# An attention and expert kernel on one core: passes in front of scatters, a new prologue, two more weight buffers, split rows

## The chip, the cores and the metric

One core of a Trainium2 chip runs the whole program. The metric is the device time in microseconds (us) of one execution; lower is better. The kernel before took 1269.19 us in the median of three runs (1267.43 to 1273.99).

## The reference

The input is x, 16 sequences of 256 tokens with 256 features, 4096 tokens in all. Two residual stages follow each other:

```
x = x + layernorm(attn(layernorm(x)))
x = x + layernorm(ffn(layernorm(x)))
```

Attention has 16 heads of 128 features; its weights come as codes times block scales. The ffn is a mixture of 64 experts: softmax gate, the best 3 of 8 groups of experts, the best 6 experts in them for each token. Each expert has room for 96 rows:

```
slot = flat * C + jnp.minimum(pos, C - 1)
buf = jnp.zeros((E * C, H), x.dtype).at[slot].set(x[tok]).reshape(E, C, H)
out = jnp.einsum('ecm,ehm->ech', jax.nn.silu(g) * u, Wd).reshape(E * C, H)
y = jnp.sum(yk * topk_w[..., None].astype(yk.dtype), axis=1)
return (y + shared).reshape(B, S, H)
```

So tokens beyond an expert's 96 places all fall on its last place, where the last one written stays. A shared expert of 352 features is added for every token.

## The kernel before, in words

The work goes through five stages.

**Prologue.** The tokens are cut into 8 batches (bp) of 512. SP's queue loads two bias tensors and the gate (L941 to L943), then x of batch 0 and the first weights. VectorE takes the statistics of batch 0 in bn_stats and a Newton iteration (`stats`), ScalarE normalises its four tiles (`normal`, L447), and `turn` transposes it: four TensorE transposes of one half into one bank, ScalarE writes the high float16 part (L512), VectorE the low part (L514), and then the same bank takes the other half. Meanwhile GpSimd multiplies weight codes by scales (L603), ScalarE and VectorE split them into high and low parts (L607, L611); the string PROLOGUE sets how these pieces mix with those of x on each engine. Then TensorE projects Q and K of the first head (L1153) and three tiles of V (L1168), which share one bank: each waits for the low part of the one before (L1595).

**Attention.** A loop of 256 units (batch, head, half), two to a head. ORDER lists what each engine does in a unit, and PLACE gives background pieces (the statistics, the gate and the scatters of earlier batches) a unit and a position on each engine. For each batch, `post_jobs` adds the residual, normalises into RT, computes the gate, picks the experts, and ranks the tokens (L791 to L817), which gives `ix`, the row in BUF for each of a token's six experts. An RT row has 321 columns: 256 features, 64 expert weights, the token's number. Then 24 `scatter`s on GpSimd's queue (L833), each an indirect DMA of 128 rows to BUF in DRAM.

**The end of attention.** The scatters of batch 6 wait for the last output projection (`wo`), and scatters named in REST wait for the progress (`saf`) of the shared expert, which runs now: up pieces U (L1246, 12 matmuls), down pieces D (L1280, 36 matmuls) on TensorE, with `act_silu` L1468, `act_high` L1476 and `act_down` L1488 on ScalarE, `dve_af` L1653 and `dve_low` L1660 on VectorE. The statistics, the turn, the gate and the ranks of batch 7 stand between them in the order that TAIL_ORDER writes out; U3 to U10 and D0, D1 stand ahead of the ranks on TensorE. The 24 scatters of batch 7 follow `ix` of that batch, with a gather of 64 tokens (L876) behind the 14th of them. SP's queue loads expert weights into a ring of NRING = 18 buffers made from memory that is free by then, waits for all scatters, and loads BUF's rows of the first six experts (L1017).

**Experts.** Per expert: turn its 96 rows (L1306), up (L1321, L1325), down (L1338), scale by the rows' weight column, and add into Y in DRAM by an indirect DMA with accumulation on GpSimd's queue (L1104), which waits for the one two experts before. ScalarE's queue loads the rows of the expert six ahead (L1523). Some pieces of the shared expert and the overflow's matrices (INTO) stand between experts.

**End.** The sums in Y are loaded, joined with the shared part, normalised and stored.

Of the kernel before, what the change touches and what calls it, by code (L numbers as in the profile page):

```python
# [49 lines left out]
NRING = 18  # L50
# [68 lines left out]
PROLOGUE = {"act": "wxwwxwxww", "dve": "xxxxxxxxxxxxxxxxxwxwxwwww"}  # L119
# [65 lines left out]
REST = {(6, 4): 3, (6, 8): 4, (6, 12): 5, (6, 16): 6, (6, 20): 7, (7, 3): 11, (7, 6): 12, (7, 9): 13, (7, 12): 14, (7, 15): 15, (7, 18): 16, (7, 21): 17}  # L185
# [33 lines left out]
def build(nc, x, wc, wsc, wo_c, wo_s, bqkv, bo, gateT, sguT, sdT, ewT, ewd, out):  # L219
    ctx = ExitStack()  # L220
    with ctx:
# [47 lines left out]
        bo1 = sb("bo1", [128, D])  # L269
        unused = sb("unused", [128, 512], F16)  # L270
        bqk = sb("bqk", [128, 3, NH])
# [26 lines left out]
        Sx = sb("Sx", [128, 4, E])  # L298
        Tm = sb("Tm", [128, 4, E + 2])
# [6 lines left out]
        Tr = sb("Tr", [128, 4, E + 2])  # L306
# [5 lines left out]
        C1 = sb("C1", [128, 4, E])  # L312
# [7 lines left out]
        zrow = sb("zrow", [128, ROW])  # L320

# [36 lines left out]
        def flat(a, dims):  # L358
# [4 lines left out]
                 10: SCf[:, 0:1216], 15: RT[:, 0, :, :].rearrange("p t c -> p (t c)")[:, 0:1216], 16: HW[3], 17: HW[4]}  # L363
# [6 lines left out]
        EG[14], ED[14] = flat(PT[:, :, :, :, :, :], "p b l t c q -> p (b l t c q)")[:, 0:704], Af[:, 512:1024]  # L370
        assert len(EG) == NRING and at[0] <= 16384 and 5 * 1216 <= LATE * 1024
# [6 lines left out]
        names = ("c0 cg cd gt S e r rs pn ph pld plp pv oh ol wo q ql k kl v vh vl xc po wm wh wl "  # L378
                 "lf lc tx th lt lh lp xr fo hd bi yi dd lb sw swh swl sg ssl saf sah sal sdn sy et ebt eg esl eac eo eow wix ec ez wt wtc wtl ids oth otl ep fv fq fa fp fd fs fn fb fx fy").split()
# [59 lines left out]
        def normal(ch, which, at, dst, src, waits=()):  # L439
# [95 lines left out]
        def x_jobs(bp):  # L535
# [14 lines left out]
            if bp:  # L550
# [90 lines left out]
        def post_jobs(bp):  # L641
# [18 lines left out]
            if last:  # L660
                PO.step("dve", END, lambda e: e.memset(LB[0:E, D:D + E], 1.0), [(s["wo"], NU)])
                PO.step("dve", END, lambda e: e.memset(LB[0:E, D + E:ROW], FAR))
# [1138 lines left out]
```

## Time and profile before

| what | us |
|---|---|
| median of three runs | 1269.19 |
| the profiled execution | 1274.76 |
| its span, first to last instruction | 1273.0 |
| TensorE busy | 1172.6 (92%) |
| VectorE busy | 944.5 (74%) |
| ScalarE busy | 870.5 (68%) |
| GpSimd busy | 658.2 (52%) |

Times in the rows below count from the start of the span. PE is TensorE's matmuls, PEld its weight loads, DVE VectorE, ACT ScalarE, POOL GpSimd, SP SyncE; a q behind the name means the engine's queue of DMA issues. L1246 is a line of the kernel. The chain of work that ended last is followed back from the last instruction, at each step to what released it; "issue" in it is time in which an engine waited for nothing that the profile shows. The granted clock over the whole span was 0.983.

### The profile page before, as it was taken

What the parts mean: (1) busy time and instruction counts of PE and PEld (TensorE: products, weight loads), DVE (VectorE), ACT (ScalarE), POOL (GpSimd) and SP (SyncE); (2) the same over time, 40 slices, a digit from 0 to 9 for tenths busy, and PEclk for the clock granted to TensorE, in tenths of its full rate; (3) what the DMA queues carried; (4) which work ended last, traced back from release to release, by engine and by line L of the source; (5) the groups of instructions that cost most, each with busy time, mean ns of one, the idle gap of its engine ahead of it and who ended that gap; (6) DMA issues with size and microseconds to landing.
All of it is one profiled execution on the core that took longest, in us unless ns stands there. A gap on an engine that the chain in (4) does not pass through costs nothing.

```text
span 1273.0 us, 25022 instructions
## 1 busy us (share of the span) xinstructions
PE 1172.6 (92%) x7360; PEld 828.3 (65%) x7360; DVE 944.5 (74%) x2773; ACT 870.5 (68%) x2327; POOL 658.2 (52%) x742
## 2 busy tenths in 40 slices
PE   4899999999999999999999999999979697999985
PEld 2466666766776676676667667666635476878864
DVE  4887688789889889979988997887855244344536
ACT  3999779878877887887888788788724332333424
POOL 4564333336654655654665565466454523444546
PEclk9999999999999999999999999999979899999998
DMA  7686677767876765565566466456428289898667
GB/s 271 161 206 144 115 135 152 166 144 179 189 183 134 121 120 104 107 122 103 101 106 110 89 105 133 77 97 110 85 58 255 78 223 223 221 256 225 132 185 250
DMA packets 402184, 190.02 MB, mean 149 GB/s; under 512 B 319312, under 2 KB 386358, under 8 KB 402048
## 3 DMA queue, kind: packets, MB, share of 16 engines
q1 hardware_dynamic: 375968, 166.38, 57.9%
q0 software_dynamic: 16416, 11.70, 5.2%
q10 hardware_dynamic: 9664, 10.30, 2.8%
q8 instruction: 63, 1.03, 0.3%
q14 instruction: 73, 0.60, 0.2%
HBM read 75.32 MB, written 64.69 MB: 110 GB/s over the span
## 4 chain that ended last, share of the span: by engine, by line
PE 66%; DVE 9%; DMA 9%; ACT 6%; issue 6%; another core or an unknown queue 2%; POOL 1%; SPq 1%; ACTq 0%; DVEq 0%; POOLq 0%
PE bank L1153 15%; PE bank L1182 14%; PE bank L1197 11%; PE bank L1168 7%; PE bank L1214 7%; DMA Y<-W,wix 6%; PE bank L1246 3%; PE bank L1338 2%; PE bank L1321 2%; ACT P L1434 1%; PE bank L1325 1%; DVE nm L1629 1%; DVE PH L1622 1%; ACT unused L617 1%
## 5 line engine op out<-in xcount | busy, mean ns | idle before, releaser
L1434 ACT ACTIVATE P<-bank,nm 128x256 f32<-128x256 f32 x512 | 237.5, 470 | 108.4 <-DVE nm L1629 98.3
L1153 PE MATMUL bank<-RB,W 128*128 128x512 f16 x1076 | 275.9, 382 | 5.3 <-DVE W L820 3.9
L1182 PE MATMUL bank<-RB 128*128 128x256 f32 x1024 | 244.6, 382 | 10.1 <-issue 6.8
L1083 POOL TENSOR_SCALAR P<-P,rr 128x256 f32<-128x256 f32 x256 | 120.4, 478 | 252.7 <-DVE rr L1611 245.5
L833 POOL DMA_INDIRECT BUF<-RT,ix x192 | 200.8, 1046 | 78.8 <-issue 36.7
L1182 PEld LDWEIGHTS bank<-RB 128*128 128x128 f32 x1024 | 185.5, 191 | 34.8 <-issue 6.8
L1153 PEld LDWEIGHTS bank<-RB,W 128*128 128x128 f16 x1076 | 105.4, 98 | 124.1 <-issue 10.0
L1629 DVE TENSOR_REDUCE nm<-bank 128x2 f32<-128x512 f32 x256 | 174.4, 682 | 11.1 <-PE bank L1182 8.6
L1214 PE MATMUL bank<-W,O 128*128 128x256 f16 x1060 | 157.0, 273 | 0.0
L1104 POOL DMA_INDIRECT Y<-W,wix x64 | 91.0, 1422 | 115.2 <-ACT W L1517 41.4
L1168 PE MATMUL bank<-W,RB 128*128 128x512 f16 x542 | 137.8, 379 | 10.1 <-DVE RB L1595 10.0
L1088 POOL TENSOR_TENSOR PH<-P,PH 128x512 f16<-128x512 f32 x86 | 101.1, 1176 | 87.3 <-ACT PH L1450 86.3
L1197 PE MATMUL bank<-PT,RB 128*128 128x256 f16 x1026 | 139.8, 273 | 1.8 <-DVE O L1635 1.8
L1197 PEld LDWEIGHTS bank<-PT,RB 128*128 128x128 f16 x1026 | 99.5, 98 | 32.2 <-issue 3.6
L1214 PEld LDWEIGHTS bank<-W,O 128*128 128x128 f16 x1060 | 103.7, 98 | 12.2
L1590 DVE TENSOR_SCALAR RB<-bank,bqk 128x512 f32<-128x512 f32 x128 | 95.2, 744 | 11.0 <-PE bank L1153 8.9
L1168 PEld LDWEIGHTS bank<-W,RB 128*128 128x128 f16 x542 | 51.8, 98 | 77.7 <-issue 17.9
L1434 ACT ACTIVATION_READ_ACCUMULATOR P<-bank,nm 128x1 f32 x512 | 102.1, 199 | 0.0
L1426 ACT ACTIVATE O<-bank,bqk 128x512 f16<-128x512 f32 x128 | 87.7, 685 | 20.2 <-PE bank L1214 19.0
L1635 DVE SCALAR_TENSOR_TENSOR O<-bank,bqk,O 128x512 f16<-128x512 f32 x128 | 95.0, 742 | 4.1 <-ACT O L1426 4.0
L1622 DVE SCALAR_TENSOR_TENSOR PH<-P,r,PH 128x256 f16<-128x256 f32 x170 | 80.8, 516 | 17.7 <-ACT PH L1446 17.1
L1595 DVE SCALAR_TENSOR_TENSOR RB<-bank,RB 128x512 f16<-128x512 f32 x128 | 87.3, 682 | 8.9 <-ACT RB L1412 8.6
(251 smaller groups left out, 2030.3 us busy)
## 6 DMA issues: line engine op xcount, KB each, us to landing
RB<-in_ewT SPq DMA_DIRECT2D x24, 352.0 KB
BUF<-zrow SPq DMA_DIRECT2D x24, 321.0 KB, 3.2
W<-BUF ACTq DMA_DIRECT2D x58, 120.4 KB
HT<-in_ewT SPq DMA_DIRECT2D x18, 352.0 KB
HT<-in_wc SPq DMA_DIRECT2D x24, 256.0 KB, 4.2
HT<-in_ws SPq DMA_DIRECT2D x24, 256.0 KB, 4.7
Y<-zrow SPq DMA_DIRECT2D x20, 256.0 KB
X<-in_x SPq DMA_DIRECT2D x8, 512.0 KB, 4.5
```

Of the source, the lines that this page charges most:

```text
L833: eng.indirect_dma_start(BUF, bass.IndirectOffsetOnAxis(ap=ix[:, rt, t, k:k + 1], axis=0), RT[:, rt, t, :], None, bounds_check=(CAP - 1) * ...
L1083: r = eng.tensor_scalar(p, p, rr[:, w % 4, t:t + 1], SP_, ALU.mult, ALU.mult)
L1088: eng.tensor_tensor(PHB[w % NPT][:, 1, :], P[:, w % 2, :], PHB[w % NPT][:, 0, :], ALU.subtract).then_inc(s["plp"], 1)
L1153: r = eng.matmul(bk_[:, :], W[:, m, a, c * 2048 + h * 128:c * 2048 + (h + 1) * 128], XT[:, bp % 2, b, c, :], start=(k == 0), stop=(k == n ...
L1168: r = eng.matmul(bV[:, :], XT[:, bp % 2, a, c, t * 128:(t + 1) * 128], W[:, 2, b, c * 2048 + hg * 512:c * 2048 + (hg + 1) * 512], start=(k ...
L1182: r = eng.matmul(bS[u % 2][:, t * 256:(t + 1) * 256], QK[:, i % 2, 0, q * 256 + t * 128:q * 256 + (t + 1) * 128], QK[:, i % 2, 1, q * 256: ...
L1197: r = eng.matmul(bO[:, q * 256:(q + 1) * 256], V[:, i // 4 % 2, a, 2 * q + kc, h % 4 * 128:(h % 4 + 1) * 128], PTB[u % NPT][:, b, :, kc, : ...
L1214: r = eng.matmul(bACC[q][:, t * 256:(t + 1) * 256], O[:, a, q * 256 + t * 128:q * 256 + (t + 1) * 128], W[:, 3, b, h * 256:(h + 1) * 256], ...
L1434: r = eng.activation(P[:, u % 2, t * 256:(t + 1) * 256], bS[u % 2][:, t * 256:(t + 1) * 256], ACT.Exp, bias=nm0[:, u % 4, t:t + 1], accum_ ...
L1590: eng.tensor_scalar(QK[:, i % 2, 1, :], bP1[:, :], 1.0 / (SX * SW), bqk[:, 1, h:h + 1], ALU.mult, ALU.add).then_inc(s["kl"], 1)
L1629: eng.tensor_reduce(nm0[:, u % 4, :], bS[u % 2][:, :].rearrange("p (t k) -> p t k", t=2), AX, ALU.max, negate=True).then_inc(s["mx"], 1)
L1635: eng.scalar_tensor_tensor(out=O[:, 1, :], in0=bO[:, :], scalar=bqk[:, 2, h:h + 1], in1=O[:, 0, :], op0=ALU.add, op1=ALU.subtract).then_in ...
```

## The change

- Rows in RT and BUF are laid out anew: expert weights 0 to 31, the token's number, 256 features, expert weights 32 to 63. An expert's rows are then loaded from its own weight column to the far side of the features only (`e_cols_of`). The weights are first computed in `Tr` and scaled into RT in two pieces; the overflow step has two pieces too.
- NRING goes from 18 to 20. The new buffers use RT of odd batches and memory of the gate (ST3, CB); SP loads them behind the rows of the first six experts.
- REST goes, and the wait of batch 6 for `wo`. In front of all 24 scatters of batch 6 and the first 14 of batch 7, GpSimd runs a `tensor_scalar` over 64 columns of `zrow` into `unused` and waits for its end.
- In the prologue the three small loads go to ScalarE's queue, and the two bias scalings on VectorE behind its prologue. Normalising batch 0 is shared by VectorE and ScalarE (two tiles each); its halves are turned into two banks. 18 matmuls on the identity run on TensorE ahead of it. The second V tile has a bank of its own.

```diff
+H32 = E // 2
+XO = H32 + 1
+SPLIT_W = ((0, 0), (H32, XO + D))
+
+
+def w_col(e):
+
+    return e if e < H32 else XO + D + e - H32
+
+
+def e_cols_of(e):
+
+    return slice(e, XO + D) if e < H32 else slice(H32, w_col(e) + 1)
+
+
+NRING = 20
...
-PROLOGUE = {"act": "wxwwxwxww", "dve": "xxxxxxxxxxxxxxxxxwxwxwwww"}
+PROLOGUE = {"act": "xwwxwxwww", "dve": "x" * 18 + "wwxxwwww"}
+WARM = 18
...
-REST = {(6, 4): 3, (6, 8): 4, (6, 12): 5, (6, 16): 6, (6, 20): 7, (7, 3): 11, (7, 6): 12, (7, 9): 13, (7, 12): 14, (7, 15): 15, (7, 18): 16, (7, 21): 17}
+PAUSED = {NP - 2: 24, NP - 1: 14}
...
+        pause, pauses = unused[:, 0:64], [0]
...
+        ST3 = sb("ST3", [128, 12 * E + 16])
+        Sx = ST3[:, 0:4 * E].rearrange("p (t e) -> p t e", t=4)
+        Tm = ST3[:, 4 * E:8 * E + 8].rearrange("p (t e) -> p t e", t=4)
...
+        still = zrow[:, 0:64]
...
+                 18: RT[:, 1, :, :].rearrange("p t c -> p (t c)")[:, 0:1216]}
...
+        EG[19], ED[19] = ST3[:, 0:704], CB[:, 0:512]
...
-                yield ch.step("act", at("act"), four, waits)
+                n = ch.n
+
+                def pair(eng):
+                    for t in range(2, 4):
+                        r = eng.tensor_scalar(dst(t), src(t), NW[which][:, 1, t:t + 1], NW[which][:, 3, t:t + 1],
+                                              ALU.mult, ALU.add)
+                    return r
+
+                def other_pair(eng):
+                    for t in range(2):
+                        r = one(t)(eng)
+                    return r
+
+                yield ch.step("dve", at("dve"), pair, waits)
+                yield ch.step("act", at("act"), other_pair, [(ch.sem, n)] + list(waits), alone=True)
...
+            turn_banks, normal_done = (bP1, bP0), XC.n
+
+            def first_turn(eng, c):
+                eng.wait_ge(s["xc"], normal_done)
+                for t in range(4):
+                    r = eng.transpose(turn_banks[c][:, t * 128:(t + 1) * 128], XN[:, t, c * 128:(c + 1) * 128],
+                                      ident[:, :])
+                r.then_inc(s["xu"], 1)
+
+            def first_high(eng, c):
+                eng.wait_ge(s["xu"], c + 1)
+                eng.activation(XT[:, bp % 2, 0, c, :], turn_banks[c][:, :], ACT.Copy, scale=SX).then_inc(s["xv"], 1)
+
             for c in range(2):
-                turn(XC, PRO, at, lambda t, c: XN[:, t, c * 128:(c + 1) * 128], c,
-                     lambda l, c=c: XT[:, bp % 2, l, c, :], [(s["cg"], 2)])
+                plan["pe"].setdefault(PRO, []).append(lambda e, c=c: first_turn(e, c))
+                plan["act"][PRO].append(lambda e, c=c: first_high(e, c))
+                XC.step("dve", PRO, lambda e, c=c: e.scalar_tensor_tensor(
+                    out=XT[:, bp % 2, 1, c, :], in0=turn_banks[c][:, :], scalar=SX, in1=XT[:, bp % 2, 0, c, :],
+                    op0=ALU.mult, op1=ALU.subtract), [(s["xv"], c + 1)])
...
-            weights = RT[:, rt, :, D:D + E]
+            weights = Tr[:, :, 0:E]
...
-            PO.step("dve", at("dve"), lambda e: e.tensor_tensor(
-                weights, weights, grec[:, :].unsqueeze(2).broadcast_to([128, 4, E]), ALU.mult))
-            PO.step("dve", at("dve"), lambda e: e.tensor_copy(RT[:, rt, :, D + E], tid[:, 4 * bp:4 * bp + 4]))
+            def scaled_weights(eng):
+                for a, b in SPLIT_W:
+                    r = eng.tensor_tensor(RT[:, rt, :, b:b + H32], weights[:, :, a:a + H32],
+                                          grec[:, :].unsqueeze(2).broadcast_to([128, 4, H32]), ALU.mult)
+                return r
+
+            PO.step("dve", at("dve"), scaled_weights)
...
+            def overflow(eng):
+                for a, b in SPLIT_W:
+                    r = eng.scalar_tensor_tensor(
+                        out=W95[:, 4 * bp:4 * bp + 4, a:a + H32], in0=pp[:, :, a:a + H32], scalar=CAP - 1.5,
+                        in1=RT[:, rt, :, b:b + H32], op0=ALU.is_ge, op1=ALU.mult)
+                return r
+
+            n = PO.step("dve", at("dve"), overflow)
...
-                        if bp == NP - 2 and t + k == 0:
-                            eng.wait_ge(s["wo"], NU)
-                        if (bp, t * 6 + k) in REST:
-                            eng.wait_ge(s["saf"], REST[bp, t * 6 + k])
+                        if t * 6 + k < PAUSED.get(bp, 0):
+                            eng.tensor_scalar(pause, still, 1.0, 0.0, ALU.mult, ALU.add).then_inc(s["pause"], 1)
+                            pauses[0] += 1
+                            eng.wait_ge(s["pause"], pauses[0])
...
+        def v_bank(j):
+            return bO if j == 1 else bV
...
-            eng.dma_start(bqk[:, :, :], bqkv).then_inc(s["cd"], 16)
-            eng.dma_start(bo1[:, :], bo.rearrange("(a n) -> a n", a=1).broadcast_to([128, D])).then_inc(s["cd"], 16)
-            eng.dma_start(gTf[:, :, :], gateT.rearrange("(c p) e -> p c e", p=128)).then_inc(s["gt"], 16)
...
-                eng.dma_start(BE[0:CAP, e, :], BUF.rearrange("(s e) c -> e s c", e=E)[e]).then_inc(s_be[e], 16)
-            expert_weights(NRING - 1)
+                eng.dma_start(BE[0:CAP, e, e_cols_of(e)], BUF.rearrange("(s e) c -> e s c", e=E)[e][:, e_cols_of(e)]).then_inc(s_be[e], 16)
+            expert_weights(17)
+            eng.wait_ge(s["hd"], 32 * NP)
+            eng.wait_ge(s["po"], PO_END)
+            expert_weights(18)
+            expert_weights(19)
...
-                eng.wait_ge(s["vl"], j)
+                if j == 2:
+                    eng.wait_ge(s["vl"], 1)
+                elif j >= 3:
+                    eng.wait_ge(s["vl"], j)
...
+            eng.wait_ge(s["cg"], 2)
+            for _ in range(WARM):
+                eng.matmul(bP1[:, 0:128], ident[:, :], ident[:, :], start=True, stop=True)
...
+            eng.dma_start(bqk[:, :, :], bqkv).then_inc(s["cd"], 16)
+            eng.dma_start(bo1[:, :], bo.rearrange("(a n) -> a n", a=1).broadcast_to([128, D])).then_inc(s["cd"], 16)
+            eng.dma_start(gTf[:, :, :], gateT.rearrange("(c p) e -> p c e", p=128)).then_inc(s["gt"], 16)
...
-                eng.dma_start(BE[0:CAP, e % NB, :], BUF.rearrange("(s e) c -> e s c", e=E)[e]
+                eng.dma_start(BE[0:CAP, e % NB, e_cols_of(e)], BUF.rearrange("(s e) c -> e s c", e=E)[e][:, e_cols_of(e)]
...
+            run_plan("dve", eng, PRO)
             eng.wait_ge(s["cd"], 16 * 2)
             eng.tensor_scalar(bqk[:, 0, :], bqk[:, 0, :], SCALE, None, ALU.mult).then_inc(s["c0"], 1)
             eng.tensor_scalar(bqk[:, 2, :], bqk[:, 2, :], SO, None, ALU.mult).then_inc(s["c0"], 1)
-            run_plan("dve", eng, PRO)
```

## Rows read from the trace of the kernel before

**Rows 1.** Stages: length; busy us of PE, PEld, DVE, ACT, POOL; granted clock, DMA share, GB/s

```profile
280.00:919.00 639.00, 624.27 (x3906) 435.80 (x3906) 560.46 (x1619) 528.85 (x1461) 367.98 (x451) 1.00 0.61 120
938.00:948.00 10.00, 3.73 (x8) 1.09 (x8) 1.76 (x11) 0.00 (x0) 6.79 (x7) 0.62 0.03 5
980.00:991.00 11.00, 6.63 (x38) 3.39 (x35) 1.42 (x3) 0.82 (x2) 6.79 (x7) 1.00 0.79 219
```

**Rows 2.** The chain that ended last, 0 to 40 us: start, length, what

```profile
2.19 4.18 DMA X<-in_x
...
10.75 2.08 ACT XN L447 x4
...
12.87 1.13 PE bank L508 x4
...
17.93 4.88 PE bank L1153 x12
22.81 1.31 PE bank L1168 x6
...
31.84 0.61 DVE nm L1629
```

**Rows 3.** The same chain, 925 to 1024 us, by line

```profile
by line: PE bank L1246 26.0%; another core or an unknown queue 23.6%; issue 19.6%; DMA BUF<-RT,ix 4.3%; PE bank L1280 4.2%; DMA W<-BUF 3.1%; ACT W L1468 2.4%; DVE W L1653 2.1%; POOL BUF L833 1.9%; ACT W L1476 1.7%; ACT L751 1.3%; ACT Sx L75
```

**Rows 4.** Waits of ScalarE, 925 to 1024 us: in total, times, longest

```profile
ACT W L1468 <- remote: 14.4, 3, 10.2
...
ACT W L1488 <- remote: 12.7, 1, 12.7
ACT W L1476 <- remote: 7.9, 1, 7.9
```

**Rows 5.** Timeline of TensorE and ScalarE, 943 to 950 us: start, length, what, idle before

```profile
943.49 0.58 PE L1246 MATMUL bank<-HT,W 128*96 128x512 f16 x1 [0.83 <-issue]
...
949.14 0.60 ACT L1488 ACTIVATE W<-bank 128x512 f32<-128x512 f32 x1 [12.66 <-remote]
```

**Rows 6.** Timeline of GpSimd, 850 to 1020 us

```profile
863.64 0.99 POOL L833 DMA_INDIRECT BUF<-RT,ix  x1 [0.16 <-issue]
...
926.27 0.97 POOL L833 DMA_INDIRECT BUF<-RT,ix  x1 [7.08 <-DVE A L654]
...
945.84 0.97 POOL L833 DMA_INDIRECT BUF<-RT,ix  x1 [0.30 <-issue]
```

**Rows 7.** Timeline of VectorE, 933.7 to 934.6 us

```profile
933.76 0.72 DVE L460 TENSOR_SCALAR A<-A,nw 128x256 f32<-128x256 f32 x2
```

**Rows 8.** Groups of GpSimd's instructions, whole span: count, busy us, mean ns, idle before

```profile
L1083 POOL TENSOR_SCALAR P<-P,rr 128x256 f32<-128x256 f32 x256 | 120.4, 478 | 252.7 <-DVE rr L1611 245.5 <-DVE nw L428 5.6 <-issue 0.8
...
L1077 POOL MEMSET L<- 128x64 f32 x1 | 0.2, 151 | 0.0
```

**Rows 9.** Timeline of VectorE, 976.4 to 977 us

```profile
976.50 0.18 DVE L817 TENSOR_SCALAR ix<-c 128x32 uint32<-128x32 f32 x1
```

**Rows 10.** Timeline of TensorE: a down piece and an up piece of the shared expert

```profile
977.33 4.12 PE L1280 MATMUL bank<-W 128*128 128x256 f16 x36 [0.79 <-DVE W L1660]
...
996.32 2.75 PE L1246 MATMUL bank<-HT,W 128*128 128x512 f16 x12
```

**Rows 11.** TensorE's last down pieces (timeline), and the chain from 1016 us

```profile
1012.80 11.02 PE L1280 MATMUL bank<-W 128*128 128x256 f16 x72 [4.61 <-ACT W L1488]
...
1016.77 4.26 DMA BUF<-RT,ix
...
1021.11 3.06 DMA W<-BUF
```

**Rows 12.** The chain of 1024 to 1060 us by line, and that stage's busy times

```profile
by line: DMA Y<-W,wix 64.6%; issue 9.2%; DMA W<-BUF 8.5%; PE bank L1246 7.2%; PE bank L1321 6.6%; PE bank L1338 4.9%; PE bank L1325 3.7%; PE bank L1306 3.0%; ACT W L1517 1.3%; DVE W L1673 1.0%; POOLq L1103 0.4%; POOLq L1104 0.3%
...
1024.00:1060.00 36.00, 34.09 (x254) 27.89 (x255) 21.19 (x81) 12.02 (x29) 12.77 (x9) 1.00 0.95 244
```

**Rows 13.** Timeline of GpSimd, 954 to 956 us

```profile
954.50 1.25 POOL L833 DMA_INDIRECT BUF<-RT,ix  x1 [0.30 <-DVE RT L460]
```

More of the change, by code:

```diff
@@ L311, in build @@
         Ls = sb("Ls", [128, E])
-        C1 = sb("C1", [128, 4, E])
+        C1 = CB[:, 0:D].rearrange("p (t e) -> p t e", t=4)
         Lt = C1
@@ L660, in post_jobs, with ones_row @@
             if last:
-                PO.step("dve", END, lambda e: e.memset(LB[0:E, D:D + E], 1.0), [(s["wo"], NU)])
-                PO.step("dve", END, lambda e: e.memset(LB[0:E, D + E:ROW], FAR))
+                def ones_row(eng):
+                    eng.memset(LB[0:E, 0:H32], 1.0)
+                    return eng.memset(LB[0:E, XO + D:ROW], 1.0)
+                PO.step("dve", END, ones_row, [(s["wo"], NU)])
+                PO.step("dve", END, lambda e: e.memset(LB[0:E, H32:XO], FAR))
             put(stats, PO, 1, at, lambda t: A[:, t, :])
@@ L683, in store @@
                     eng.wait_ge(s["hd"], 32 * bp)
-                eng.dma_start(rows(Hd, h), RT[:, rt, 2 * h:2 * h + 2, 0:D]).then_inc(s["hd"], 16)
+                eng.dma_start(rows(Hd, h), RT[:, rt, 2 * h:2 * h + 2, XO:XO + D]).then_inc(s["hd"], 16)
             def keep(eng, h, n=n):
@@ L701, in last_turn @@
                     for t in range(4):
-                        r = eng.transpose(banks[c][:, t * 128:(t + 1) * 128], RT[:, rt, t, c * 128:(c + 1) * 128],
+                        r = eng.transpose(banks[c][:, t * 128:(t + 1) * 128], RT[:, rt, t, XO + c * 128:XO + (c + 1) * 128],
                                           ident[:, :])
@@ L719, in post_jobs @@
             else:
-                ready = halves(PO, at, lambda c: RT[:, rt, :, c * 128:(c + 1) * 128], lambda l, c: AH[:, l, c, :, :])
+                ready = halves(PO, at, lambda c: RT[:, rt, :, XO + c * 128:XO + (c + 1) * 128], lambda l, c: AH[:, l, c, :, :])
                 def turned(eng, l):
@@ L819, in post_jobs @@
                 -1.0, 8192.0, ALU.mult, ALU.add), w)
-            n = PO.step("dve", at("dve"), lambda e: e.scalar_tensor_tensor(
-                out=W95[:, 4 * bp:4 * bp + 4, :], in0=pp, scalar=CAP - 1.5, in1=weights,
-                op0=ALU.is_ge, op1=ALU.mult))
+            def overflow(eng):
[5 more added lines that the diff above has]
+            n = PO.step("dve", at("dve"), overflow)
             p1_busy[pe_at(1)] = (PO.sem, n)
@@ L1074, in _ @@
             c(eng.memset(zrow[:, :], 0.0), True)
-            c(eng.memset(zrow[:, ROW - 1:ROW], FAR))
+            c(eng.memset(zrow[:, H32:XO], FAR))
             c(eng.memset(MC[:, :], 0.0))
@@ L1167, in proj_v @@
                     for a, b in passes(1, low):
-                        r = eng.matmul(bV[:, :], XT[:, bp % 2, a, c, t * 128:(t + 1) * 128],
+                        r = eng.matmul(v_bank(j)[:, :], XT[:, bp % 2, a, c, t * 128:(t + 1) * 128],
                                        W[:, 2, b, c * 2048 + hg * 512:c * 2048 + (hg + 1) * 512],
@@ L1594, in v_low @@
                 eng.wait_ge(s["vh"], j + 1)
-                eng.scalar_tensor_tensor(out=V[:, j // 4 % 2, 1, j % 4, :], in0=bV[:, :], scalar=SV / (SX * SW),
+                eng.scalar_tensor_tensor(out=V[:, j // 4 % 2, 1, j % 4, :], in0=v_bank(j)[:, :], scalar=SV / (SX * SW),
                                          in1=V[:, j // 4 % 2, 0, j % 4, :], op0=ALU.mult, op1=ALU.subtract
```

29 lines of the change are left out of this document (14 added, 15 removed).

## The prediction

> **What bounds it now.** I read the table of stages first, then the chain of work that ended last, stage by stage, and then the timelines of the engines named in it. Between 280 and 919 us TensorE is busy 624.27 of 639 us [rows 1]. That is the attention loop. The change gives its engines only a few short VectorE pieces more, so I leave its pace alone and look at what stands before and behind it.
>
> Before it, the chain is one serial thread: load of x, statistics, four normalising passes of ScalarE, two turns through one bank, projections, three V tiles each waiting for the one before, and the first row maximum at 31.84 us [rows 2].
>
> Behind it, from 925 to 1024 us, the chain reads strangely [rows 3]: 23.6% (23.4 us) is charged to "another core or an unknown queue" on a program of one core, and 19.6% (19.4 us) to "issue". There ScalarE stands still for 14.4, 12.7 and 7.9 us, 35.0 in all, with no releaser in the program [rows 4]. From 938 to 948 it runs nothing, and TensorE gets through 8 matmuls [rows 1], with gaps like the 0.83 us ahead of a matmul in the middle of an accumulation, where the code has no wait [rows 5]. GpSimd is meanwhile issuing indirect scatters, 16 in a row from 926.27 to 945.84, one each 1.28 us on average [rows 6], and ScalarE moves again at 949.14 [rows 5]. DMA is 3% busy then, so it isn't bandwidth. The stall of 10.2 us lies in another such burst. In the attention stage 144 scatters run, never more than two in a row in the timeline of GpSimd; each then stands behind a tensor operation, as in the row at 863.64 [rows 6], and TensorE loses nothing. So I read it thus: a long unbroken run of scatters holds back the other engines' instructions.
>
> **Start of the kernel.** Three small loads leave SP's queue, so the load of x is issued at 0.80 instead of 2.19 us: **-1.39**. They go to ScalarE's queue, whose first arithmetic is needed only after the statistics; should a landing be late, the bias scalings, now behind VectorE's prologue, wait, and with them the first Q eviction, not V. Normalising: ScalarE does two of four passes, 2.08 to 1.04 [rows 2], while VectorE does two in 0.72 [rows 7]: **-1.0**. Turning: before, from 12.87 to 17.93 us, two rounds of 1.13 (turn) + 0.61 (high part) + 0.70 (low part) in sequence. After, both turns run back to back; ScalarE's queue has two weight pieces (0.6 each) between normalising and the first high part, so from the end of normalising: 1.15 + 0.6 + 0.05 + 0.7 for the first half, and 0.6 to 0.7 + 0.6 for the second: about 3.7 instead of 5.06: **-1.4**. The first projection starts near 14.15 instead of 17.93, **-3.8**.
>
> The Q and K projections took 4.88 us for 12 matmuls, 0.407 each, and the next six 1.31, or 0.218 each [rows 2]: the ratio of the clock's two levels, 1.2 and 2.4 GHz, after TensorE had idled 1.4 us and more between turns. The 18 added matmuls end well before the turns, and TensorE idles again for some 3.5 us. If the higher level holds, Q and K end by 16.8; if not, at 19.0. Either way V waits for its last weight piece, which VectorE now does last, near 17.1. V0 and V1 then run in two banks without waiting for each other; V2 waits for V0's low part only. Adding 1.31 each, 0.6 + 0.7 for the last pair and the gate's 0.46, the first row maximum comes at 23.1 (warm) or 25.0 (cold) instead of 31.84. Term: -6.8 to -8.7; I take **-7.5**, between, as nothing shows whether the clock survives that gap. What could eat it is GpSimd's weight scaling, whose last prologue load waits for DMA; it has slack until about 28.
>
> **Behind attention: the scatters.** Removed are seven waits of the last batch and five of the one before on the shared expert's progress, and the wait for the last output projection; the scatters of batch 6 then start when their indices are written, near 919, not 926.27. Added are 38 passes, each followed by a wait for itself. No row has the operation. Bounds: a 64-column memset, 151 ns, and a 256-column pass, 478 ns [rows 8]; a pass of 64 columns lies nearer the first, say 0.2. With the hops around it the spacing grows from 1.275 to about 1.47 us. Batch 6: 24 x 1.47 = 35 us, done near 954. Batch 7: 14 x 1.47 + 11 x 1.275 (with the token gather) = 34.6 us on the path. Queued behind a waiting pass on GpSimd are only further scatters; the reads of the expert rows wait for those.
>
> What the path gains hangs on when the last batch's indices are ready, 976.50 before [rows 9]. Without stalls, TensorE's written order ahead of them needs eight up pieces of up to 2.75 and two down pieces of 4.1 [rows 10], some 31 us with turn and gate: 956, and VectorE's ranking, some 4 us, gives 960. Then 34.6, landing 4.26 and the row read 3.06 [rows 11]: experts start near 1002.5, not 1024.2, **-21.6**. TensorE's own tail, last piece from 1012.80 to 1023.82 [rows 11], would end near 990. If the stalls stay, TensorE ends where it did: 0. I take two thirds, **-14**: nearer the attention rows, where other GpSimd work between scatters comes with no loss, but not all of it, since a pass of 0.2 us is far shorter than the 0.93 us and more that separates them there, and the last ten scatters have none.
>
> **Experts.** An expert's rows shrink from 321 to 273.5 columns on average (289-e, then 226+e): 18 KB less of 120.4 (96 rows of 321 floats), 1.17 MB in all, 4.8 us of DMA at 244 GB/s. Early in this stage DMA is 95% busy and 64.6% of the chain is the landing of accumulating scatters [rows 12]. Two more weight buffers don't cut bytes; they ask for 1.06 MB sooner, into that busy stretch: up to +4.3. Later TensorE sets the pace, so saved bytes are partly worth nothing. Term +4 to -5; I take **-2**, since bytes gone stay gone. The halved VectorE pieces add about 0.25 us per batch, under TensorE in attention, 0.25 at most on the last path.
>
> **Sum:** -7.5 - 14 - 2 = -23.5. The profiled execution took 1274.76 us (span 1273.0 and 1.76 around it), so it would take 1251.3; it stands 5.6 above the median of the runs, 1269.19, from which the same sum gives 1245.7, rounded to **1246**.
>
> **Rivals.** (1) The passes change nothing: the stalls aren't the scatters' doing, or 0.2 us is too short. For it: the stretch 980 to 991 also has DMA 79% busy [rows 1]. Against: the stretch at 3%. Tail 0, so -7.5 - 2: **1260** (1255 to 1265). The Trainium skill, Runtime: NRT & Kernel Launch, Instruction fetch mechanics, says that sequencers stream their instructions ahead and that crossing a block is mostly hidden; by that rule there is no instruction stall to win back. The trace speaks against it where TensorE takes 1.4 us for one matmul.
>
> (2) The passes wait for VectorE. A scatter that started beside VectorE work took 1.25 instead of 0.97 [rows 13]. If each pass on the last path lost about 0.45, 14 of them cost 6 us: **1252**. The Trainium skill, SBUF — State Buffer, SBUF: two separate sides, says that a GpSimd operation that reads SBUF and a VectorE one with two SBUF inputs exclude each other; that would be this loss.
>
> (3) Slower: the crawl spreads. The passes don't break the run, no wait for progress interrupts it any more, and it starts at 919, inside the last attention units, where TensorE is the bound. From 938 to 948 TensorE was busy 37%. At that rate over 919 to 954 it loses 22 us, against about 9 before; the second run, unbroken for 34.6 us, loses some 7 more. +20 - 7.5 - 2 gives **1280**. It decides once the tail loses over 16 us.
>
> (4) The warming does nothing: that is the cold end of the first term, 2 us, and in the range.
>
> **Chances.** Forecast 0.63, own range 1233 to 1256; (1) 0.20; (2) 0.10; (3) 0.07. Half a per cent is 6.3 us, about what a measurement of this kernel can tell from no change, so the bound of "faster" is 1262.9. Forecast, (2) and 0.14 of (1) lie below: 0.87. The rest of (1) and 0.02 of (3) are within: 0.08. Slower: 0.05. The range 1233 to 1262 leaves out (3), the top of (1) and a tail of 0.05 below.
>
> **What would show it.** First row maximum near 23 to 25 us; Q and K matmuls near 0.22 each if the clock held. GpSimd spacing near 1.47 us with a pass in front; ScalarE's unexplained idle from 925 on down from 35 us to under 12, no crawl of TensorE; indices of batch 7 less than 45 us behind the end of attention (51 before); experts starting 15 to 25 us earlier in all. Wrong, if ScalarE's unexplained idle stays above 25 us, if attention slows in its last 10 us, or if the first row maximum isn't before 27.

## The result, and the profile after

The changed kernel takes **1264.47 us** (median of 12 runs, 1258.04 to 1268.84) against 1270.45 for the kernel before in the same session (12 runs, 1265.46 to 1279.19): a ratio of 0.9936, 95% interval 0.9917 to 0.9955. It went the way that I had forecast, and by well under half the size. The profiled execution took 1264.98 us with a span of 1263.2, 9.8 less than the 1273.0 before. By stage, from the timeline of TensorE: the end of attention (the end of the last matmuls of the output projection) moved from 925.49 to 921.96, **-3.5**; from there to the first turn of the experts it took 93.4 us instead of 98.7, **-5.3**; from there to the end 247.8 instead of 248.8, **-1.0**. These 9.8 us are the difference of one profiled execution each. The one before took 1274.76 us, 4.3 above its median, the one after 0.5 above its own; between the medians lie 6.0 us, and no trace here shows in which stage the other 3.8 lie.

The start of the kernel, in the timeline of the changed kernel (start, length, what, idle before); these lines answer to [rows 2] and, for the VectorE pair, to [rows 7]:

```profile
9.30 1.09 ACT L469 ACTIVATE XN<-X,nw 128x256 f32<-128x256 f32 x2 [5.79 <-DVE nw L465]
9.30 2.11 DVE L498 TENSOR_SCALAR XN<-X,nw 128x256 f32<-128x256 f32 x2
11.47 1.97 PE L604 MATMUL bank<-ident,XN 128*128 128x128 f32 x8 [3.04 <-DVE XN L498]
15.14 2.74 PE L1224 MATMUL bank<-RB,W 128*128 128x512 f16 x6 [1.71 <-DVE RB L615]
18.36 2.56 PE L1224 MATMUL bank<-RB,W 128*128 128x512 f16 x6 [0.47 <-issue]
20.75 2.75 PE L1242 MATMUL bank<-W,RB 128*128 128x512 f16 x12
27.37 1.28 DVE L1709 TENSOR_REDUCE nm<-bank 128x2 f32<-128x512 f32 x2
```

Normalising starts 1.45 us earlier (9.30 for 10.75) and the turns follow each other, but VectorE's two passes take 2.11 us where two of the same size took 0.72 [rows 7]. Q starts at 15.14, K at 18.36, V at 20.75, and the first row maximum comes at 27.37 instead of 31.76.

Behind attention, the groups of GpSimd's instructions between 900 and 1030 us (count, busy us, mean ns, idle before):

```profile
L900 POOL DMA_INDIRECT BUF<-RT,ix x52 | 53.6, 1031 | 33.9 <-POOL unused L895 17.2 <-issue 5.2 <-DVE CB L913 1.6
L895 POOL TENSOR_SCALAR unused<-zrow 128x64 f16<-128x64 f32 x38 | 11.7, 308 | 1.4
```

and its timeline in that stretch, which answers to [rows 6]:

```profile
973.20 1.01 POOL L900 DMA_INDIRECT BUF<-RT,ix  x1 [0.78 <-POOL unused L895]
974.25 0.26 POOL L895 TENSOR_SCALAR unused<-zrow 128x64 f16<-128x64 f32 x1
975.29 1.01 POOL L900 DMA_INDIRECT BUF<-RT,ix  x1 [0.78 <-issue]
...
1009.90 0.97 POOL L900 DMA_INDIRECT BUF<-RT,ix  x1 [0.30 <-issue]
1011.18 0.97 POOL L900 DMA_INDIRECT BUF<-RT,ix  x1 [0.30 <-issue]
```

A pass takes 0.26 us, but behind the wait on it GpSimd stands 0.78 us before it issues the scatter. A paused scatter so costs 2.08 us in the plain case (973.20 to 975.29), and 2.17 in the mean of both batches; one without costs 1.28.

What the passes bought is seen in ScalarE's waits from 925 to 1024 us (in total, times, longest), the stretch of [rows 4]:

```profile
ACT W L1588 <- PE bank L1402: 30.1, 2, 28.3
ACT W L1548 <- PE bank L1323: 20.8, 10, 4.4
ACT W L1568 <- PE bank L1357: 4.1, 3, 1.4
ACT W L1548 <- issue: 4.0, 2, 2.1
```

Every line that named no releaser of the program ("remote", 35.0 us before) is gone. In its place the first line: ScalarE waits 28.3 us in one piece for the experts. In the timelines of VectorE (answering to [rows 9]) and of TensorE (the end of attention first; the rest answers to [rows 11]) the indices of the last batch are ready 18.4 us earlier, TensorE's own tail ends at 990.50, and then nothing is left to do:

```profile
958.07 0.34 DVE L878 TENSOR_SCALAR ix<-c 128x32 uint32<-128x32 f32 x1
```

```profile
920.92 1.04 PE L1288 MATMUL bank<-W,O 128*128 128x256 f16 x8
...
982.45 8.05 PE L1357 MATMUL bank<-W 128*128 128x256 f16 x72
1015.37 0.58 PE L1383 MATMUL bank<-ident,W 96*128 96x96 f32 x2 [24.87 <-DMA W<-BUF]
```

The stage table of 991 to 1018 us says the same (columns as in [rows 1]): TensorE busy 2.09 of 27 us, at a granted clock of 0.54, and GpSimd the busiest engine.

```profile
991.00:1018.00 27.00, 2.09 (x11) 1.82 (x12) 1.74 (x8) 0.14 (x1) 15.35 (x18) 0.54 0.21 59
```

So a stall was removed and a new bound put in its place: the issue of the scatters.

### The profile page after: what moved, and what is told of

The parts are those of the page before. It is cut to its first block, busy times and chain, and to the rows that moved or that the text cites. A ratio compares the mean times of both kernels' runs of the same rounds, so it can differ in the third digit from the quotient of the medians.

```text
span 1263.2 us, 25150 instructions
## 1 busy us (share of the span) xinstructions
PE 1172.6 (93%) x7396; PEld 835.9 (66%) x7396; DVE 952.6 (75%) x2794; ACT 869.5 (69%) x2325; POOL 672.7 (53%) x780
## 3 DMA queue, kind: packets, MB, share of 16 engines
q0 software_dynamic: 16416, 11.70, 5.1%
## 4 chain that ended last, share of the span: by engine, by line
PE 61%; DVE 13%; DMA 9%; issue 7%; ACT 6%; POOL 2%; SPq 1%; ACTq 0%; POOLq 0%; DVEq 0%
PE bank L1224 14%; PE bank L1256 13%; PE bank L1271 10%; DMA Y<-W,wix 7%; PE bank L1242 7%; PE bank L1288 7%; PE bank L1323 3%; PE bank L1415 2%; DVE nm L1709 2%; POOL BUF L900 2%; PE bank L1398 2%; ACT P L1514 1%; DVE PH L1702 1%; DMA X<-in_x 1%; PE bank L1402 1%
## 5 line engine op out<-in xcount | busy, mean ns | idle before, releaser
L1288 PEld LDWEIGHTS bank<-W,O 128*128 128x128 f16 x1060 | 103.7, 98 | 12.2
L1702 DVE SCALAR_TENSOR_TENSOR PH<-P,r,PH 128x256 f16<-128x256 f32 x170 | 80.7, 516 | 18.4 <-ACT PH L1526 17.2
```

Of the source, the lines that this page charges most:

```text
L1288: r = eng.matmul(bACC[q][:, t * 256:(t + 1) * 256], O[:, a, q * 256 + t * 128:q * 256 + (t + 1) * 128], W[:, 3, b, h * 256:(h + 1) * 256], ...
```

## The experiments

Each kernel is the changed one with the edit shown, timed beside the kernel before.

**No pass at all.** Does a scatter without a pass hold up the other engines?

```diff
-PAUSED = {NP - 2: 24, NP - 1: 14}
+PAUSED = {}
```

> The changed kernel without any of its 38 passes (and without the waits on progress of the kernel before). Theory A (a long unbroken run of scatters holds back the other engines' instructions, and the passes cure it): ScalarE's idle without a releaser between the end of attention and the experts comes back, from about 0 to over 20 us; scatter spacing 1.28 us; time between the changed kernel and 10 us above it, 1262 to 1275. Theory B (the stalls came from the waits on progress that were removed, or from the transfers, and the passes do nothing): no unexplained idle, scatters done some 25 us sooner, time near 1248.

1282.99 us (9 runs), ratio 1.0106 (1.0074 to 1.0138): slower than the kernel before, and 8 us above the range that I had given to my theory A. ScalarE's waits from 905 to 1040 us:

```profile
ACT W L1548 <- remote: 29.2, 5, 17.3
ACT O L1506 <- remote: 26.2, 1, 26.2
...
ACT W L1556 <- remote: 4.4, 1, 4.4
```

59.8 us without a releaser. The longest piece (26.23 us) lies in the timeline of ScalarE beside the run of GpSimd, 25 scatters from 913.07 on:

```profile
943.73 0.69 ACT L1506 ACTIVATE O<-bank,bqk 128x512 f16<-128x512 f32 x1 [26.23 <-remote]
```

```profile
913.07 0.97 POOL L900 DMA_INDIRECT BUF<-RT,ix  x1 [0.30 <-issue]
...
943.68 0.97 POOL L900 DMA_INDIRECT BUF<-RT,ix  x1 [0.30 <-issue]
```

ScalarE moves again when the last scatter of the run starts. TensorE stands 25.79 us behind it, waiting for the output that ScalarE and VectorE make. Bandwidth isn't the reason: from 917 to 943 us the DMA moved 6 GB/s. The passes are the only difference between the two kernels, so this is the slower rival's mechanism, and it is what the passes prevent: the scatters do stop ScalarE, and TensorE with it.

**Passes without a stall behind them.** The pass stays in front of each of the 38 scatters, but the wait is for the pass four before (eight regions in place of one).

```diff
-                            eng.tensor_scalar(pause, still, 1.0, 0.0, ALU.mult, ALU.add).then_inc(s["pause"], 1)
+                            eng.tensor_scalar(unused[:, 64 * (pauses[0] % 8):64 * (pauses[0] % 8) + 64], still, 1.0, 0.0, ALU.mult, ALU.add).then_inc(s["pause"], 1)
...
-                            eng.wait_ge(s["pause"], pauses[0])
+                            if pauses[0] > 4:
+                                eng.wait_ge(s["pause"], pauses[0] - 4)
```

> The 38 passes stay, but GpSimd waits for the pass four places back, not for the one just issued. Theory A1 (another operation between two scatters is enough, the wait only costs): spacing near 1.5 us instead of 2.08, no unexplained idle, experts start some 12 us sooner, time near 1252. Theory A2 (it is the wait, which keeps GpSimd's queue from running ahead, that lets the other engines through): spacing near 1.5 us, unexplained idle of ScalarE over 15 us again, time 1262 or more.

1256.85 us (4 runs), ratio 0.9892 (0.9825 to 0.9959). GpSimd's timeline:

```profile
967.96 1.01 POOL L901 DMA_INDIRECT BUF<-RT,ix  x1 [0.17 <-issue]
969.00 0.26 POOL L895 TENSOR_SCALAR unused<-zrow 128x64 f16<-128x64 f32 x1
969.43 1.00 POOL L901 DMA_INDIRECT BUF<-RT,ix  x1 [0.17 <-issue]
```

The idle is 0.17 instead of 0.78 and the spacing 1.47 us in the plain case (1.60 in the mean), the very figure of my sum. It was the wait for the engine's own last instruction that cost the difference, not the pass. ScalarE's unexplained idle is 14.5 us, between my two theories: not all of the stop is gone. In its timeline, the first and the last of the five pieces:

```profile
922.89 0.69 ACT L1507 ACTIVATE O<-bank,bqk 128x512 f16<-128x512 f32 x1 [4.59 <-remote]
...
1000.09 0.60 ACT L1569 ACTIVATE W<-bank 128x512 f32<-128x512 f32 x1 [5.14 <-remote]
```

The first lies in attention's own end, which came at 925.47, 3.5 us later than in the changed kernel. From there to the experts (1006.41) it took 80.9 us, 17.8 less than before.

**Fewer passes.** Every second scatter, then every third, has its pass and its wait.

```diff
-                        if t * 6 + k < PAUSED.get(bp, 0):
+                        if t * 6 + k < PAUSED.get(bp, 0) and k % 2 == 0:
```

(`k % 3` for every third.)

> A pass, with its wait, in front of every second of the 38 scatters only. Theory A, with the bound now at GpSimd: mean spacing 1.68 us, batch 6 done near 956, experts start 10 to 13 us sooner, no unexplained idle since runs of two did no harm in attention; time near 1253. Theory C (GpSimd is not what holds the experts up, for instance the landing of the scatters or the weights are): time within 4 us of 1264.

> A pass in front of every third of the 38 scatters. Theory A: mean spacing 1.55 us, experts start 12 to 15 us sooner if a run of three does no harm, time near 1251; if a run of three already holds the other engines back, unexplained idle of ScalarE of 5 to 15 us and a time above that of every second one. Theory C: within 4 us of 1264.

1250.6 us (0.9836, 0.9779 to 0.9893) and 1250.95 us (0.984, 0.9783 to 0.9898), four runs each. With every second one paused, in the timelines of TensorE and ScalarE:

```profile
996.40 0.60 ACT L1568 ACTIVATE W<-bank 128x512 f32<-128x512 f32 x1 [7.21 <-remote]
...
1002.38 0.58 PE L1383 MATMUL bank<-ident,W 96*128 96x96 f32 x2 [1.30 <-DMA W<-BUF]
```

The experts start at 1002.38, 13.0 us earlier than in the changed kernel. All of the remaining 7.2 us of unexplained idle lies beside the last ten scatters, which have no pass; with every third paused it is 11.8 us, in the same place (ScalarE's timeline):

```profile
993.66 0.60 ACT L1568 ACTIVATE W<-bank 128x512 f32<-128x512 f32 x1 [3.88 <-remote]
...
1002.21 0.60 ACT L1568 ACTIVATE W<-bank 128x512 f32<-128x512 f32 x1 [7.95 <-remote]
```

Half the waits, and 13.9 us less: the change's own waits cost most of what it could have gained.

**The old waits in place of the passes**, all else as changed. What is the gain of the other parts alone?

```diff
-PAUSED = {NP - 2: 24, NP - 1: 14}
+REST = {(6, 4): 3, (6, 8): 4, (6, 12): 5, (6, 16): 6, (6, 20): 7, (7, 3): 11, (7, 6): 12, (7, 9): 13, (7, 12): 14, (7, 15): 15, (7, 18): 16, (7, 21): 17}
...
-                        if t * 6 + k < PAUSED.get(bp, 0):
-                            eng.tensor_scalar(pause, still, 1.0, 0.0, ALU.mult, ALU.add).then_inc(s["pause"], 1)
...
+                        if bp == NP - 2 and t + k == 0:
+                            eng.wait_ge(s["wo"], NU)
+                        if (bp, t * 6 + k) in REST:
+                            eng.wait_ge(s["saf"], REST[bp, t * 6 + k])
```

> The changed kernel with the 13 waits of the kernel before in front of its scatters instead of the 38 passes; prologue, ring and split rows stay changed. Theory 'other parts': prologue (first row maximum 4.4 us earlier, attention's end 3.5 earlier) and experts (1.0 shorter) are all that is gained besides the tail, so 1270.5 - 3.5 - 1 = 1266, and the tail, from attention's end to the experts' start, is as long as before (99 us; 94 in the changed kernel), with 25 to 45 us of unexplained idle of ScalarE. Rival: the tail of before also gains from the earlier attention end or the split rows: 1262 or less.

1265.69 us (4 runs), ratio 0.9936 (0.9915 to 0.9957). This is the ratio of the changed kernel itself. The tail from attention's end (922.67) to the experts (1020.73) is 98.1 us, as before, with 25.7 us of unexplained idle (the lines of ScalarE's waits, 905 to 1040 us):

```profile
ACT W L1548 <- remote: 13.8, 3, 10.3
ACT W L1568 <- remote: 11.9, 2, 10.9
```

So as they stand in this change, the 38 passes gain nothing that these runs can tell; the measured gain is that of the other parts. The 4.7 us between this tail and the 93.4 of the changed kernel come from one profiled execution each, and this one (1269.65) lies 4.0 above its median.

**One pass every six scatters**, in both batches whole.

```diff
-PAUSED = {NP - 2: 24, NP - 1: 14}
+PAUSED = {NP - 2: 24, NP - 1: 24}
...
-                        if t * 6 + k < PAUSED.get(bp, 0):
+                        if t * 6 + k < PAUSED.get(bp, 0) and k == 0:
```

> The changed kernel with a pass and its wait in front of every sixth scatter only, but of both batches whole (8 passes instead of 38). Theory 'a run ends where GpSimd waits': ScalarE stands still only until GpSimd next stands still, so stops are of at most some 7 us (six scatters at 1.28), mean spacing 1.41 us, and the last ten scatters are broken too; unexplained idle of ScalarE 15 us or less, last scatter ends some 34 us behind the indices of the last batch, experts start near 1000 to 1004: 1247 to 1251. Rival 'mean rate': idle depends on the mean spacing alone, which lies between that without passes (1.28 us, 60 us of idle, 1283) and with every third paused (1.55, 12 us, 1251): 25 to 40 us of idle, 1260 to 1270.

1264.49 us (4 runs), ratio 0.9945 (0.9927 to 0.9964). My theory missed, the rival held: 30.6 us of idle. ScalarE's timeline:

```profile
934.42 0.60 ACT L1548 ACTIVATE W<-bank 128x512 f32<-128x512 f32 x1 [10.69 <-remote]
...
943.78 0.60 ACT L1548 ACTIVATE W<-bank 128x512 f32<-128x512 f32 x1 [6.57 <-remote]
...
951.76 0.60 ACT L1568 ACTIVATE W<-bank 128x512 f32<-128x512 f32 x1 [5.92 <-remote]
```

The passes in that stretch start at 933.04, 941.71 and 950.47. The first two make breaks of 1.1 us from scatter to scatter; ScalarE goes on 1.4 and 2.1 us after the start of the pass, but for three or four instructions only. The third stands behind the last scatter of batch 6: the next one comes at 975.42, and ScalarE runs on. An earlier one, at 924.25, passes inside the stop of 10.69 us without any effect.

**Five passes every six scatters.** Is it the number of breaks or the time in them?

```diff
-                        if t * 6 + k < PAUSED.get(bp, 0):
-                            eng.tensor_scalar(pause, still, 1.0, 0.0, ALU.mult, ALU.add).then_inc(s["pause"], 1)
+                        for _ in range(5 if k == 0 and PAUSED.get(bp, 0) else 0):
+                            eng.tensor_scalar(pause, still, 1.0, 0.0, ALU.mult, ALU.add).then_inc(s["pause"], 1)
```

(both batches whole here too.)

> As with a pass in front of every sixth scatter, but five passes in a row there, each waited for, so that GpSimd's break is some 2.5 to 4 us long instead of 1.3 and the mean spacing 1.7 to 1.9 us, that of every second scatter paused. Theory 'a portion per break': a break lets the stopped engines run on only by a limited piece of program, however long it is, so six scatters without a break stop ScalarE as before: 20 to 35 us of unexplained idle, 1262 to 1275. Rival 'mean rate': only the mean spacing counts, so 5 to 12 us of idle, and 1250 to 1256.

1252.73 us (4 runs), ratio 0.9853 (0.9822 to 0.9884), with 12.2 us of idle. GpSimd's timeline shows the break, 2.4 us between the end of one scatter and the start of the next:

```profile
969.17 0.97 POOL L900 DMA_INDIRECT BUF<-RT,ix  x1 [0.30 <-issue]
970.17 1.56 POOL L895 TENSOR_SCALAR unused<-zrow 128x64 f16<-128x64 f32 x5
972.51 1.00 POOL L900 DMA_INDIRECT BUF<-RT,ix  x1 [0.78 <-POOL unused L895]
```

As many breaks as with one pass, and 12 us faster: my "portion per break" falls too, and how long GpSimd stands counts. The table has the versions in order of the mean spacing, from scatter to scatter within batch 6 and within the first 14 of batch 7. Beside it stands ScalarE's unexplained idle, next to these 38 scatters and next to the last ten. The kernel before, timed beside them, took 1270.5 to 1272.7 us, so the ratios compare better than the times:

| passes | spacing, us | idle beside the 38, us | beside the last ten, us | time, us | ratio |
|---|---|---|---|---|---|
| none | 1.28 | 50.5 | 9.4 | 1282.99 | 1.0106 |
| before every sixth of all 48 | 1.42 | 26.2 | 4.5 | 1264.49 | 0.9945 |
| before every third of the 38 | 1.60 | 0 | 11.8 | 1250.95 | 0.984 |
| before each of the 38, wait four late | 1.60 | 9.4 | 5.1 | 1256.85 | 0.9892 |
| five in a row before every sixth of all 48 | 1.64 | 8.6 | 3.6 | 1252.73 | 0.9853 |
| before every second of the 38 | 1.72 | 0 | 7.2 | 1250.6 | 0.9836 |
| before each of the 38 (the change) | 2.17 | 0 | 0 | 1264.47 | 0.9936 |

The more time GpSimd leaves free per scatter, the less ScalarE stands still. That isn't all: at nearly the same spacing, 1.60 to 1.64 us, runs of three with an unmet wait between them left nothing beside the 38, while a pass before each without such a wait left 9.4 us and runs of six 8.6, in one profile each. Which property of a break counts these runs don't separate. Between 1.60 and 1.72 us the times lie between 1250.6 and 1256.85. Below, ScalarE stops; above, the scatters themselves are the bound. In the change the last ten cost no idle, since ScalarE had run out of work by then (its last instruction ahead of the experts ends at 991.14, the last ten start at 999.60).

**More warming**, on the kernel with every second scatter paused, as all that follow; one execution.

```diff
-WARM = 18
+WARM = 27
```

> The kernel with every second scatter paused, with 27 instead of 18 warming matmuls, so that TensorE works until 10.5 to 11.8 us, with the turns from 11.7. Theory 'the gap of 3 to 4 us dropped the clock': granted clock 1.0 in 11.3 to 18 us, Q projections at 0.22 us each instead of 0.43, so Q ends 1.3 us earlier; V then waits for VectorE's last weight piece (19.5), so the first row maximum comes 0.4 to 1.3 us earlier than 27.1. Rival: the clock follows something else; Q stays at 0.43 each and the row maximum at 27.0 to 27.4. Time 1249 to 1252 by either.

1251.39 us; row maximum at 27.17. TensorE's gap before the turns shrank to 2.31 us (4.20 with 18) and nothing moved: the turns took 1.97 us for eight matmuls and Q 2.74 for six, at a granted clock of 0.50 between 15 and 18 us. The rival of that expectation held.

**The first input normalised by ScalarE alone**; one execution.

```diff
-PROLOGUE = {"act": "xwwxwxwww", "dve": "x" * 18 + "wwxxwwww"}
+PROLOGUE = {"act": "xwwxwxwww", "dve": "x" * 17 + "wwxxwwww"}
...
-                yield ch.step("dve", at("dve"), pair, waits)
-                yield ch.step("act", at("act"), other_pair, [(ch.sem, n)] + list(waits), alone=True)
+                yield ch.step("act", at("act"), four, waits)
```

> The kernel with every second scatter paused, with the first input normalised by ScalarE alone as before (four passes of 0.55), VectorE's pair left out. Theory 'the pair gains nothing beside GpSimd's weight work' (2.1 to 2.6 us for the pair instead of 0.72): the turns start 0 to 0.4 us earlier than the 11.3 to 11.7 with the pair, and the row maximum stays within 0.5 us of 27.1. Rival: the pair is worth its 1 us: the turns start at 12 us or later. Time 1249 to 1252 by either.

1260.14 us. The turns start at 11.32 without the pair, 11.70 with it: the pair gains nothing at the turns. The row maximum came at 27.74, 0.66 later than with the pair, since VectorE's first two weight pieces now took 3.16 us and the low halves stood behind them. The time missed my 1249 to 1252: the experts started 3.3 us later and took 5.5 longer, with a granted clock of 0.94 from 1120 to 1180 us where it was 1.00 with the pair. One execution can't say how much of that is the edit.

**Longer warming and another order in the prologue.**

```diff
-PROLOGUE = {"act": "xwwxwxwww", "dve": "x" * 18 + "wwxxwwww"}
-WARM = 18
+PROLOGUE = {"act": "xwwxxwwww", "dve": "x" * 20 + "wwwwww"}
+WARM = 34
```

> The kernel with every second scatter paused, with 34 warming matmuls (TensorE busy until the turns at 11.7) and with the two low halves of the first input ahead of all weight pieces on VectorE and ScalarE's second high half ahead of its third weight piece. If TensorE's idle gap before the turns dropped the clock, Q projections take 0.22 us each instead of 0.43; if not, 0.43 as with 18 and 27. The order lets Q start at 14.6 to 14.9 instead of 15.1 to 15.4, but the weight pieces of V then end later, near 19.5 to 20: first row maximum 26.5 to 27.5, so within 1 us of 1250.6. Rival: the weights are not the bound; the row maximum comes near 25, and 1248.

1255.4 us (4 runs), ratio 0.9878 (0.9853 to 0.9903): 4.8 above the median without the edit, though the intervals overlap (0.9779 to 0.9893), and the row maximum at 31.15 instead of 27.08, outside both of my ranges. I missed what Q waits for. VectorE's timeline:

```profile
14.32 1.67 DVE L663 SCALAR_TENSOR_TENSOR W<-HT,W 128x512 f16<-128x512 f32 x1
...
15.92 1.74 DVE L663 SCALAR_TENSOR_TENSOR W<-HT,W 128x512 f16<-128x512 f32 x1
```

Q needs the first two weight pieces. They end at 17.66 here, and Q starts at 17.76. Of the clock: warmed up to the turns themselves, these took 1.09 us for eight, and the table of stages has 1.00 from 11.3 to 13.6 us; then TensorE idled 5.07 us, and Q ran at 0.44 each at 0.50.

**Whole rows, and 18 weight buffers**, one edit each.

```diff
-    return slice(e, XO + D) if e < H32 else slice(H32, w_col(e) + 1)
+    return slice(0, ROW)
```

> The kernel with every second scatter paused, but whole rows of 321 columns read for each expert instead of 273.5 on average (1.17 MB more). Theory 'bytes gone stay gone': +2 to +5 us in the stage of the experts (247.2 us with the split), so 1252.5 to 1255.5. Rival 'hidden': the stage is bound by TensorE and by the accumulating scatters, whose bytes do not change: within 1 us of 1250.6.

```diff
-NRING = 20
+NRING = 18
...
-            expert_weights(18)
-            expert_weights(19)
```

> The kernel with every second scatter paused, with 18 weight buffers for the experts instead of 20. Theory 'the two more only ask earlier for the same bytes': stage of the experts within 1.5 us of 247.2, time 1249 to 1252. Rival: the deeper ring carries the stage over its first, transfer-bound third: +3 us or more without it, 1253.5 or more.

1252.47 us (0.9855, 0.9827 to 0.9882) and **1249.25 us** (0.9828, 0.9804 to 0.9852), four runs each; the intervals of both overlap that of the kernel with split rows and 20 buffers (0.9779 to 0.9893). Neither part is shown to be worth anything: the medians lie within 2 us of 1250.6, but the intervals are up to 7 us wide on either side, so that a price of a few us isn't excluded. The profiled executions don't bear out the two forecasts of a cost either: the stage of the experts took 245.2 us with whole rows and 240.1 with 18 buffers, against 247.2, though these two executions lie 2.7 and 5.1 us under their medians. The last is the fastest version that I ran, by its median: every second scatter paused, 18 buffers, 1.7% under the kernel before.

## Why the prediction was wrong, step by step

**The mechanism** was right. Unbroken runs of scatters stop the other engines (59.8 us of ScalarE's time without passes), breaks end it (0 us with all 38), and the passes are the only difference between these two kernels. The rival by which the passes change nothing is refuted by the first experiment. That the measured 1264.47 lies in its range, 1255 to 1265, is chance: it had the stalls stay, and they went, but the passes took about as much as they gave. The slower rival's mechanism is real, but it needs the passes gone. What it is in the other engines that the scatters hold back no run shows. The Trainium skill, Runtime: NRT & Kernel Launch, Instruction fetch mechanics, has the cost of crossing a block of instructions "mostly hidden"; if it is their instructions that stand still, which stays open, 59.8 us is not hidden. The DMA view has a hint and no more: without passes the queue that it calls "q8 instruction" moved nothing from 917 to 943 us, where it moved 4 packets in the changed kernel. But ScalarE went on at 943.73 and that queue's next packet came only at 946.25, so it may as well be that engines which stand still ask for nothing.

**The step that failed** is "with the hops around it the spacing grows from 1.275 to about 1.47 us". It is a mis-sized term: 2.08 us, and 2.17 in the mean. The pass I had nearly right (0.2 taken, 0.26 measured); the hop I had not. GpSimd loses 0.78 us between a wait that isn't yet met and the next scatter, against 0.30 in a row and 0.17 after a wait long met. The rest follows in the prediction's own terms, each moved 3.5 us ahead with the end of attention: the indices of the last batch were to be ready at 956.5 (958.07), but batch 6, to be done "near 954", so now 950.5, ended at 967.97, and the first scatter of the last batch began at 969.04, 12.5 us late; its 34.6 us became 43.1 (to the last issue's end at 1012.15), 8.5 more; landing and row read took 3.2 us instead of 7.3. The prediction's own terms (960, 34.6, 4.26 and 3.06) add up to 1001.9, not to the 1002.5 that it names; 1001.9 - 3.5 + 12.5 + 8.5 - 4.1 = 1015.3, measured 1015.37. I had taken two thirds of 21.6 for the tail, -14; it gave -5.3. With half the waits the tail is 80.2 us (922.15 to 1002.38), -18.5, more than the two thirds; with the late wait, whose plain spacing is the 1.47 of the forecast, it is -17.8. So at about that spacing the tail's term is paid.

**The prologue** is the second step that failed. It gave -4.4 at the row maximum, of -7.5: -2.8 up to the first projection, of -3.8, and -1.6 from there, of -3.7. At 27.37 the row maximum isn't before 27, which the prediction had named as a sign of being wrong. Issue and landing of x: -1.45, as forecast (-1.39). From the end of normalising to Q 3.67 us, as forecast (3.7). Normalising: -1.0 forecast, 0 measured, since the pair of VectorE took 2.11 us beside GpSimd's weight multiplications. The cold end for Q and K was right by the duration (2.74 and 2.56 us for six, 0.46 and 0.43 each, with 0.407 taken), though not by its reason: with K warm in other runs (1.46 us for six) V still began at 19.5 to 20, because K starts only behind VectorE's fourth weight piece (at 18.36 in the changed kernel, for its end at 18.25) and V behind K. I had V's last piece, the sixth, "near 17.1"; it ended at 19.46. The timeline of VectorE in the changed kernel has:

```profile
15.00 1.58 DVE L663 SCALAR_TENSOR_TENSOR W<-HT,W 128x512 f16<-128x512 f32 x1
...
18.18 1.28 DVE L663 SCALAR_TENSOR_TENSOR W<-HT,W 128x512 f16<-128x512 f32 x2
```

Some 1.6 us a piece until GpSimd ends at 17.71, then 0.64. The second rival had this collision in it, but at the passes, where it is small: 38 passes took 11.7 us in all, 1.8 over 38 x 0.26. The Trainium skill, SBUF — State Buffer, SBUF: two separate sides, says that a VectorE operation with two SBUF inputs and a GpSimd operation that reads SBUF exclude each other at a shared pair of ports. The weight pieces, of that kind, agree, with 1.58 us beside GpSimd's work and 0.64 behind it. For the normalising pair (2.11 us for 0.72), which has one such input, the same section of the Trainium skill makes it hang on VectorE's mode, which no trace here shows. I cited it for the passes and not for the weight pieces, where it decided. The three small loads moved to ScalarE's queue cost nothing on the path: the first eviction of Q waits 1.35 us for the bias scalings, as I had named, but V follows K on TensorE regardless. Of the 4.4 us, 3.5 were left at the end of attention, in one profile each; in the runs with the same prologue and no stop inside attention that end lay between 921.96 and 926.00.

**The experts**: -1.0 for -2 forecast, and neither of its two parts can be told from nothing.

**The sum** by what was measured: -3.5 - 5.3 - 1.0 = -9.8, the difference of the spans, of which 6.0 stand in the medians.

Smaller slips of the prediction change nothing in this: the 16 scatters from 926.27 on are 1.30 us apart in the mean, not 1.28; in the attention stage one run of three scatters stands beside the pairs, from 915.16; the terms given for the row maximum add up to 22.8 and 24.7, not 23.1 and 25.0.

## What to carry to other kernels

A break that has to be made between instructions of one queue should stand in front of every second or third instruction only (1250.6 and 1250.95 us here), or be made with a wait that is already met (1256.85; the intervals overlap); count the stand behind an unmet wait (0.78 us here), not just the instruction put in. When a stall is cured by slowing its source, look for the point where the source becomes the bound, and try the dose on both sides: here the best of those tried was a half to a third of the one chosen. Work moved to VectorE while GpSimd runs tensor operations is to be priced from rows where both run.

## What I had not expected of the hardware

A wait on GpSimd's own last instruction delays the indirect scatter behind it by 0.78 us; one on an instruction four back by 0.17, less than the 0.30 between two scatters with no wait at all. The stop of ScalarE depends on how long GpSimd leaves off and not only on how often: eight single passes left 30.6 us of idle, eight groups of five 12.2. TensorE's clock was at the lower of its two levels for Q with 18, 27 and 34 warming matmuls (2.74 us for six with the first two, 5.28 for Q and K together with the last). The gap ahead of the turns alone doesn't tell the level at these: a gap of 2.31 us before the turns left these at 1.97 us for eight matmuls, while in other runs a gap of 3.34 or 3.60 us left them at 1.10 and 1.09.
